# Cross-attention, scan and experts on eight cores: four score banks and one bank for all context sums

## The diff under test

Scores rotate over four banks, and all sums lie in `pv_ps`. A head's first sum now waits for the normalisation of the head before it, not of the one two before. The sums run 14 chunks behind the scores, two more than before, so two more chunks are left behind the last slot. Exponentials and shifts of four chunks stand at other banks, the last two pieces in the slot after. The q projection moves from bank 3 to 4, the k fold from 4 to 6, the output projection from 3 to 4, the v projection from 1 to 2, the turn of the context from 6 to 7. GpSimd splits `wvo` of head 0 before it scales `wout`. The diff, cut to its core:

```diff
         def pv_bank(i):
-            return (pv_ps[:] if i % 2 == 0 else sc_ps[:, 3])[:, 0:2 * CTX].rearrange("p (h e) -> p h e", h=2)
+            return pv_ps[:, 0:2 * CTX].rearrange("p (h e) -> p h e", h=2)
...
             for i in range(NKV):
+                if 1 <= i:
+                    split_wvo(i - 1)
                 if i == 1:
...
-                if 1 <= i:
-                    split_wvo(i - 1)
...
-                if bank >= 3:
-                    pe.wait_ge(copied, bank - 2)
+                if bank >= 4:
+                    pe.wait_ge(copied, bank - 3)
...
-                        if i >= 2:
-                            pe.wait_ge(ctxn_ok, i - 1)
+                        if i >= 1:
+                            pe.wait_ge(ctxn_ok, i)
...
                 for b in range(2 * NB):
                     bank_scores(i, b)
                     if i >= 2:
-                        if b == 1 and i >= 3:
-                            project_v(i - 3)
-                        if b == 6:
+                        if b == 2:
+                            if i >= 3:
+                                project_v(i - 3)
+                            spread_top(i - 1)
+                        if b == 6 and i < LAST:
+                            fold_k(i + 1)
+                        if b == 7:
                             turn_context(i - 2)
-                        if b == 2:
-                            spread_top(i - 1)
                         context_sums(1)
                         if b == 1:
                             turn_top(i - 1)
                         context_sums(1)
...
+                        if b == 4:
+                            if i < LAST:
+                                project_q(i + 1)
+                            if i >= 3:
+                                project_out(i - 3)
...
                 if i == 1:
-                    context_sums(6)
+                    context_sums(4)
...
-            context_sums(3)
+            context_sums(4)
+            turn_top(LAST)
             project_v(LAST - 2)
-            context_sums(1)
-            turn_top(LAST)
             context_sums(2)
             spread_top(LAST)
             project_out(LAST - 2)
-            context_sums(4)
+            context_sums(6)
             fold_wvo()
...
@@ ScalarE
-                    if b == (1, 3)[i > 0] and i < LAST:
+                    if b == (1, 3, 4)[min(i, 2)] and i < LAST:
                         take_q(i + 1)
-                    if i >= 1 and b in EXP_AT[i == 1]:
-                        exponentials(i - 1, PIECE * EXP_AT[i == 1].index(b), PIECE)
+                    if b == (5, 6)[i > 1] and 1 <= i < LAST:
+                        high_qk(i + 1)
+                    if i >= 1 and b in (4, 6):
+                        exponentials(i - 1, PIECE * (b // 2 - 2), PIECE)
+                    if i >= 2 and b in (0, 2):
+                        exponentials(i - 2, PIECE * (b // 2 + 2), PIECE)
...
@@ VectorE
                 for b in range(1, 7):
-                    if b == (4, 6)[i > 0] and i < LAST:
+                    if b == 4 and i == 0:
+                        low_qk(1)
+                    raise_top(i, b)
+                    if b == 1 and i >= 2:
+                        shift_scores(i - 2, 3 * PIECE, PIECE)
+                    if b == 2 and i >= 3:
+                        low_v(i - 3)
+                    if b == 5 and i >= 2:
+                        take_context(i - 2)
+                    if b == (5, 6)[i > 1] and 1 <= i < LAST:
                         low_qk(i + 1)
-                    raise_top(i, b)
-                    if b == 1 and i >= 3:
-                        low_v(i - 3)
-                    if b == 4 and i >= 2:
-                        take_context(i - 2)
-                    if i >= 1 and b in SHIFT_AT[i == 1]:
-                        shift_scores(i - 1, PIECE * SHIFT_AT[i == 1].index(b), PIECE)
-
+                    if i >= 1 and b in (3, 5, 6):
+                        shift_scores(i - 1, PIECE * (3, 5, 6).index(b), PIECE)
+
+            shift_scores(LAST - 1, 3 * PIECE, PIECE)
```

More of the change, by code:

```diff
@@ L33 @@
 PIECE = 4
-SHIFT_AT, EXP_AT = ((2, 3, 4, 6), (3, 4, 5, 6)), ((3, 4, 5, 7), (4, 5, 6, 7))
 CTX = P + 1
@@ L256, in last_turn @@
         def last_turn(h):
-            return turned_ps[:, 0:P] if h == 0 else pv_ps[:, 0:P]
+            return turned_ps[:, 0:P] if h == 0 else sc_ps[:, 0, 0:P]
         def pv_bank(i):
-            return (pv_ps[:] if i % 2 == 0 else sc_ps[:, 3])[:, 0:2 * CTX].rearrange("p (h e) -> p h e", h=2)
+            return pv_ps[:, 0:2 * CTX].rearrange("p (h e) -> p h e", h=2)
         def hT_bank(c):
@@ L422, in bank_scores @@
                     pe.wait_ge(ctxT_low, b // 2 + 1)
-                if bank >= 3:
-                    pe.wait_ge(copied, bank - 2)
+                if bank >= 4:
+                    pe.wait_ge(copied, bank - 3)
                 for c in range(2):
-                    dst, chunk = sc_ps[:, bank % 3, c * 2 * P:(c + 1) * 2 * P], slice((2 * b + c) * P, (2 * b + c + 1) * P)
+                    dst, chunk = sc_ps[:, bank % 4, c * 2 * P:(c + 1) * 2 * P], slice((2 * b + c) * P, (2 * b + c + 1) * P)
                     last = split_products(dst, ctxT_hi[:, chunk], ctxT_lo[:, chunk], qk_hi[:, i % 2], qk_lo[:, i % 2], True, True)
@@ L432, in turn_top @@
                 pe.wait_ge(topped, i + 1)
-                if i >= 3:
-                    pe.wait_ge(outT_ok, i - 2)
+                if i >= 2:
+                    pe.wait_ge(outT_ok, i - 1)
                 for h in range(2):
@@ L528, in slot @@
                         context_sums(1)
-                    if i == 1:
-                        if b == 2:
+                        if b == 4:
[3 more added lines that the diff above has]
+                                project_out(i - 3)
+                    else:
+                        if b == 2 and i == 1:
                             turn_top(0)
-                        if b == 3:
+                        if b == 3 and i == 1:
                             spread_top(0)
-                    if i < LAST:
-                        if b == (1, 3)[i > 0]:
+                        if b == (1, 3)[i]:
                             project_q(i + 1)
-                        if b == (3, 4)[i > 0]:
+                        if b == (3, 4)[i]:
                             fold_k(i + 1)
-                    if b == 3 and i >= 3:
-                        project_out(i - 3)
                 if i == 1:
-                    context_sums(6)
+                    context_sums(4)
             pe.wait_ge(const_ok, 1)
@@ L746, in copy_scores @@
                     t = 2 * b + c
-                    last = nc.scalar.activation(st[i % 3][:, t], sc_ps[:, (NB * 2 * i + b) % 3, c * 2 * P:(c + 1) * 2 * P], ACT.Identity,
+                    last = nc.scalar.activation(st[i % 3][:, t], sc_ps[:, (NB * 2 * i + b) % 4, c * 2 * P:(c + 1) * 2 * P], ACT.Identity,
                                                 bias=pen[:, t:t + 1], scale=SCALE)
@@ L809, in _ @@
                 for b in range(2 * NB):
-                    if b == (4, 6)[i > 0] and i < LAST:
-                        high_qk(i + 1)
-                    if b == 7 and i >= 2:
-                        high_outT(i - 2)
+                    if b == 0 and i >= 3:
+                        high_outT(i - 3)
+                    if b == 4 and i == 0:
+                        high_qk(1)
                     copy_scores(i, b)
-                    if b == 1 and i >= 3:
+                    if b == 2 and i >= 3:
                         high_v(i - 3)
@@ L818, in _ @@
                         take_below(i - 1)
-                    if b == (1, 3)[i > 0] and i < LAST:
+                    if b == (1, 3, 4)[min(i, 2)] and i < LAST:
                         take_q(i + 1)
-                    if i >= 1 and b in EXP_AT[i == 1]:
-                        exponentials(i - 1, PIECE * EXP_AT[i == 1].index(b), PIECE)
+                    if b == (5, 6)[i > 1] and 1 <= i < LAST:
[4 more added lines that the diff above has]
+                        exponentials(i - 2, PIECE * (b // 2 + 2), PIECE)
+            high_outT(LAST - 2)
+            exponentials(LAST - 1, 2 * PIECE, PIECE)
             high_v(LAST - 2)
+            exponentials(LAST - 1, 3 * PIECE, PIECE)
             take_below(LAST)
@@ L996, in _ @@
                 if i >= 1:
+                    raise_top(i - 1, 7)
+                    pair_top(i - 1)
                     if i >= 3:
                         low_outT(i - 3)
-                    raise_top(i - 1, 7)
-                    pair_top(i - 1)
                     pair_max(i - 1)
@@ L1004, in _ @@
                 for b in range(1, 7):
-                    if b == (4, 6)[i > 0] and i < LAST:
-                        low_qk(i + 1)
-                    raise_top(i, b)
-                    if b == 1 and i >= 3:
-                        low_v(i - 3)
-                    if b == 4 and i >= 2:
-                        take_context(i - 2)
```

(16 more changed lines are left out.)

## The computation

```python
scores = jnp.einsum('bhtd,bhsd->bhts', q, k) / scale
scores = jnp.where(mask, scores, -jnp.inf)
attn = jax.nn.softmax(scores, axis=-1)
out = jnp.einsum('bhts,bhsd->bhtd', attn, v)
return out @ Wo
```

## The kernel as it stood

| what | value |
|---|---|
| median of 3 runs | 185.95 us (185.79 to 197.08) |
| profiled execution | 184.05 us, span of its slowest core 182.3 us |
| spans of the 8 cores | 179.2 to 182.3 us |
| busy share of the span | PE 93%, DVE 67%, ACT 61%, POOL 21% |
| PE busy, 64 to 76 us, 76 to 88 us, 88 to 100 us | 12.00, 12.00, 12.00 us |
| PE busy, 36 to 52 us; granted clock there | 12.73 of 16.00 us; 0.89 |
| w_sb (2992 KB): issued, us to landing | at 15.60 us, 22.8 us |
| wqk_sb of head 3: issued, landed | at 35.60 us, 40.27 us |
| ScalarE copy of 128x256 out of PSUM (`take_below`) | 0.37 us |
| VectorE normalisation of one head (L961, L966) | 0.16 us and 0.42 us |

### Profiler output for the unedited kernel

The page is one execution under the profiler, slowest core; times in us unless marked ns, Lnnn a source line. Parts: engine busy times, 40 slices in busy tenths (PEclk is TensorE's granted clock), DMA queues, the critical chain, the costliest instruction groups (busy, mean ns, idle before and its releaser), DMA issues.

```text
span 182.3 us, 3669 instructions; the slowest of 8 cores (179.2 to 182.3 us)
## 1 busy us (share of the span) xinstructions
PE 169.3 (93%) x1421; PEld 156.3 (86%) x1421; DVE 122.0 (67%) x226; ACT 111.1 (61%) x239; POOL 38.5 (21%) x48
## 2 busy tenths in 40 slices
PE   5979999929999999999999999999969999999991
PEld 5869899929999999999999999999969997996550
DVE  0459899674668677797767786778967725674541
ACT  2259878716865768657776758676574520595630
POOL 2152029733000600230050006003500011141100
PEclk9999999996999999999999999999999999999999
DMA  5995399843000030030004000200200791000000
GB/s 127 209 289 189 91 336 339 313 166 135 8 4 0 14 133 0 0 120 27 0 0 149 0 2 2 74 0 4 61 11 0 253 365 76 0 4 2 4 0 7
DMA packets 5524, 16.01 MB, mean 88 GB/s; under 512 B 772, under 2 KB 1796, under 8 KB 5124
## 3 DMA queue, kind: packets, MB, share of 16 engines
q1 hardware_dynamic: 5332, 15.46, 26.4%
q10 hardware_dynamic: 176, 0.33, 0.5%
HBM read 15.76 MB, written 0.03 MB: 87 GB/s over the span
## 4 chain that ended last, share of the span: by engine, by line
PE 67%; DMA 9%; SPq 7%; DVE 5%; POOL 5%; issue 3%; ACT 1%; DVEq 0%; ACTq 0%
PE sc_ps L463 15%; PE pv_ps L463 10%; DMA wout<-in_wout_t 7%; PE sc_ps L380 6%; PE sc_ps L382 5%; PE sc_ps L381 5%; SPq L278 4%; POOL wout L348 3%; PE misc_ps L407 3%; DMA wqk_sb<-in_wqk 3%; PE sc_ps L512 2%; PE sc_ps L720 2%; PE sc_ps L606 2%; PE tr_ps L443 1%; PE misc_ps L414 1%
## 5 line engine op out<-in xcount | busy, mean ns | idle before, releaser
L380 PE MATMUL sc_ps<-qk_hi,ctxT_hi 128*128 128x256 f32 x128 | 41.3, 323 | 0.8 <-DVE qk_lo L923 0.8
L382 PE MATMUL sc_ps<-qk_hi,ctxT_lo 128*128 128x256 f32 x128 | 36.3, 284 | 0.0
L381 PE MATMUL sc_ps<-qk_lo,ctxT_hi 128*128 128x256 f32 x128 | 36.1, 282 | 0.0
L380 PEld LDWEIGHTS sc_ps<-qk_hi,ctxT_hi 128*128 128x128 f32 x128 | 24.5, 191 | 2.0 <-DVE qk_lo L923 1.7
L326 POOL TENSOR_TENSOR wvo_hi<-wvo_sb,zero 128x640 fp32r<-128x640 f32 x7 | 10.1, 1449 | 76.0 <-PE tr_ps L382 71.9
L381 PEld LDWEIGHTS sc_ps<-qk_lo,ctxT_hi 128*128 128x128 f32 x128 | 24.4, 191 | 0.3
L382 PEld LDWEIGHTS sc_ps<-qk_hi,ctxT_lo 128*128 128x128 f32 x128 | 24.2, 189 | 0.0
L747 ACT ACTIVATE s_even<-sc_ps,pen 128x256 f32<-128x256 f32 x48 | 19.6, 479 | 4.7 <-PE sc_ps L382 4.4
L747 ACT ACTIVATE s_odd<-sc_ps,pen 128x256 f32<-128x256 f32 x48 | 19.8, 484 | 4.0 <-PE sc_ps L382 3.9
L935 DVE TENSOR_TENSOR upper<-upper,s_even 128x512 f32<-128x512 f32 x18 | 15.0, 832 | 5.3 <-ACT s_even L747 4.8
L935 DVE TENSOR_TENSOR upper<-upper,s_odd 128x512 f32<-128x512 f32 x18 | 14.4, 801 | 4.9 <-ACT s_odd L747 4.7
(11 more groups left out here) (240 smaller groups left out, 327.1 us busy)
## 6 DMA issues: line engine op xcount, KB each, us to landing
w_sb<-in_w SPq DMA_DIRECT2D x1, 3072.0 KB, 12.4
w_sb<-in_w SPq DMA_DIRECT2D x1, 2992.0 KB, 22.8
wvo_sb<-in_wvo SPq DMA_DIRECT2D x8, 320.0 KB, 2.9
wqk_sb<-in_wqk SPq DMA_DIRECT2D x7, 320.0 KB, 3.4
win<-in_win_t SPq DMA_DIRECT2D x1, 1288.0 KB, 15.2
ctxT_raw<-in_ctx_t SPq DMA_DIRECT2D x4, 256.0 KB, 8.6
wout<-in_wout_t SPq DMA_DIRECT2D x1, 512.0 KB, 12.0
wqk_sb<-in_wqk ACTq DMA_DIRECT2D x1, 320.0 KB, 4.4
```

The source lines that it names most:

```text
L380: nc.tensor.matmul(dst, w_hi, x_hi, start=begins, stop=False)
L381: nc.tensor.matmul(dst, w_hi, x_lo, start=False, stop=False)
L382: return nc.tensor.matmul(dst, w_lo, x_hi, start=False, stop=ends)
```

## Timing with the edit

Run time went up by 2.9%.

The changed kernel is slower: the ratio of its time to that of the kernel before is 1.029, with a 95% interval of 1.022 to 1.036. A second set of runs on another chip gave 1.026 (1.014 to 1.037). Some executions ran with the cores of a die at a lower clock; they are in a median such as the 196.57 us of the changed kernel (190.20 to 204.98), and not in the ratios, for which its times are 190.20 and 190.91 us.

The account below looks back on a forecast made before the run. The prediction took TensorE to set the pace between 52 and 134 us. From 185.95 us it took off 1.2 us of waiting and added a 2.6 us wait, about 187.3 us, with a range of 183.0 to 191.5 us.

Parts of the forecast that it names:

- The mechanism: In each of six slots, a head's first sum waits for the one bank until VectorE has normalised the previous head.
- Its size: The added wait for the normalised head: 0.4 to 0.9 us in each of six slots, taken as 2.6 us in all.
- The sum: Over the whole kernel: 185.95 us, less 1.2 us of waiting, plus 2.6 us of added wait, about 187.3 us.
- a fourth bank lets the engines drift: In the six slots, the reason for taking 2.6 us of added wait from a span of 2.4 to 5.4 us.
- TensorE waits for nothing, so the fourth bank has no wait to remove: Between 52 and 134 us, TensorE is busy 12.00 of 12.00 us in middle stages, so a fourth score bank removes nothing.
- The weights of head 3: TensorE's 3.3 us wait for these weights shrinks through earlier issue and later asking; together about 1.2 us less waiting.
- The tail "about even": Behind the last slot, two chunks more and a reordered start were expected to come out about even.
- The gain of 1.2 us at the start: At head 3's weights: 0.5 us from earlier issue, 1.6 us from later asking, less 0.9 us for two chunks.
- The likeliest verdict, within 2%: For the whole kernel's time, a change within 2% was given a chance of 0.56.
- the 30% for slower: For the whole kernel's time, slower by over 2% was given a chance of 0.30.

Follow-up runs that it names:

- run 28: Not a run or kernel: "run" is a verb here, as the sums run 28 chunks, or 14 banks, behind the scores.

## Review

### Why the prediction was right or wrong

**The main cause, which the runs show.** The changed kernel is 2.9% slower (1.022 to 1.036) because in each of six slots (a slot is the stretch in which the scores of one head are made) TensorE waits for VectorE to normalise a finished head before it may reuse the one bank of sums: 8.8 us on the slowest core, 8.2 to 9.5 us on all. The normalisation stands behind a running maximum, and in five of the six slots that maximum runs beside GpSimd's split of the weights wvo into high and low parts and takes 1.95 us instead of 0.69 us. With the normalisation alone moved ahead of that maximum the wait was gone and the ratio 1.001 (0.997 to 1.005). With GpSimd's work alone taken out of these slots the wait fell to 1.1 to 3.2 us and the ratio to 0.993 (0.987 to 0.999), beside 1.026 for the changed kernel on the same chip. With the banks alone put back, so that the sums again use two, that wait was gone and the ratio 1.016 (1.011 to 1.021); what is left there is a wait of 0.67 us a slot for qk_lo, the low part of the folded k. In slots 3 to 6 VectorE makes it in an unbroken row of work behind the same held maximum.

**The mechanism was right.** The prediction said that one bank adds a wait in six slots, for a normalisation queued behind ScalarE's copy and VectorE's maximum of bank five. It is there, six times. In slot 2, where GpSimd does nothing beside that maximum, the wait is 1.25 us, as ScalarE's exponentials came late and its copy of bank five behind them (an earlier maximum in that slot had taken 1.70 us beside GpSimd); in slots 3 to 6 it is 1.4 us each, in slot 7 1.85 us.

**Its size was the step that failed.** The sum took the maximum at 0.7 to 1.18 us, the wait at 0.4 to 0.9 us a slot, and then 2.6 us for all six slots, on the ground that a fourth bank lets the engines drift. Measured were 1.25 to 1.9 us a slot and 8.8 us in all. Two things were mis-sized. First, the maximum: 0.69 us alone, 1.95 us beside GpSimd. The trace of the kernel before had it already, a maximum of 1.97 us at 94.60 us beside the POOL operation at 94.46 us; I had priced it from a line of 1.18 us, another slot's, without asking why it was not 0.69 us; that one too ended 0.56 us after a GpSimd operation (126.00 to 128.10 us). Second, no drift shows: the wait is 1.41 or 1.42 us in each of slots 3 to 6. That it cannot show, because the dependence runs through TensorE's own last sums in the same slot, is argued from the code and not shown. With GpSimd's work taken out and the maximum at 0.69 us, the wait was 0.15 us a slot in slots 3 to 6 and 2.1 us in all on the slowest core (1.1 to 3.2 us by core), against the 2.6 us of the sum. So the collision, absent from the sum, is what made the loss.

**"TensorE waits for nothing, so the fourth bank has no wait to remove"** was half right. The rows of busy time hid small waits, since a matmul's modelled end covers a short gap behind it. The lines of its weight load (PEld) show them in the kernel before:

```profile
PEld tr_ps L436 <- DVE top L942: 1.7, 7, 0.5
PEld sc_ps L380 <- DVE qk_lo L923: 1.7, 5, 0.9
```

(The maximum of a head is `top`.) In the changed kernel each of the two is left with one wait (2.8 us for top behind the last slot, 0.9 us for qk_lo). Its slot of 17.82 us less the wait of 1.42 us is 16.40 us, against 16.88 us before: about half a us a slot came back, which the prediction had not counted. The same subtraction gives 16.41 us with the normalisation moved ahead (16.64 less 0.23), 16.41 us without GpSimd's work (16.56 less 0.15), and 16.51 us with the banks put back to three for scores and two for sums under the new order (17.18 less 0.67). So most of the half us seems to come with the new order, and at most 0.1 us with the fourth score bank; no run tried either alone.

**The weights of head 3.** The prediction gave 1.2 us less waiting: 0.5 us for the earlier issue, behind a 2992 KB transfer, 1.6 us for asking one bank later, less 0.9 us for two chunks of sums no longer made before it. On the core that had waited 3.3 us the wait went, but only three of the eight cores had waited at all (1.7, 3.3 and 1.3 us), and asking later delays the others: the q projection of head 3 starts at 40.58 us on the mean of the cores, against 38.99 us before. This term failed too. With the split moved ahead alone, in the kernel before, the weights landed about 3 us earlier on one core and no earlier on the two others where both landings can be read (38.8 and 39.1 us before, 39.0 and 39.1 us then); GpSimd's split ran beside VectorE's first maxima (1.57 and 1.87 us for 0.69 us), and the q projection of head 3 started on average where it had, at 39.0 us. At the spread of the maximum in slot 3 the changed kernel is ahead only on the one core with the long wait (54.51 to 53.52 us between the slowest cores); on the mean of the eight it is 1.1 us behind (52.14 to 53.22), with two chunks less summed and the 1.25 us wait of slot 2 already in it. The prediction had read one core's wait as the kernel's.

**The tail "about even".** It cost more. From the spread in slot 7 to the end the kernel with the normalisation moved ahead took 61.5 us, the kernel before 60.3 us: two chunks of sums more (0.9 us; 28 chunks are left behind the last slot, 26 before, as the sums run 28 chunks, or 14 banks, behind the scores, and not the 14 chunks told of the change), and a wait of 2.5 us for the last top, where the kernel before waited 1.4 us for outT_lo, the low part of a turned head, and 0.3 us for top. These 1.2 us take back what that kernel gains earlier, 0.3 us on the mean of the cores up to slot 3 and 1.0 us in the four slots after it, which agrees with its ratio of 1.001.

**The sum.** Predicted +1.4 us, within 2%; measured about +5 us. The range of 183.0 to 191.5 us held the times of 190.20 and 190.91 us. The wrong term was above all the wait: 2.6 us for 8.8 us. The gain of 1.2 us at the start did not come either, and the half us a slot that came back was not in the sum. The likeliest verdict, within 2%, was missed by it, and the 30% for slower held what happened.

### What to carry to other kernels

When two stages share a buffer, price the release of the buffer as a chain through the order of the engine that releases it, and put the releasing operation first in that order: here one moved line was worth 2.8% (1.029 to 1.001). Take the price of each link from a line in the same neighbourhood, and where a duration varies (0.69, 1.18, 1.95 us for one shape), find out what ran beside the long ones before using any of them. Moving a colliding operation helps only if the engine has slack at the new place; holding GpSimd's split back cut one wait from 8.8 to 1.7 us, put up another of 4.4 us, and the slot stayed at 17.76 us. Read a wait on all cores before counting on its removal: here the 3.3 us for weights stood on the slowest core, and on the mean of the eight the start became 1.1 us longer.

### What the runs showed of the hardware

In these runs VectorE's operations with two inputs in SBUF did not slow down a little beside GpSimd's tensor operations, they stood still. The maximum (128x512, 0.69 us) began at 97.11 us, while a GpSimd operation ran from 96.97 to 98.52 us, and ended at 99.06 us, 0.54 us behind it. Operations on PSUM went through in the same company: the reciprocal of pv_ps took 0.17 us and the product of pv_ps with rz 0.42 us within a GpSimd operation from 93.70 to 95.25 us, the same as without one.

It can also be GpSimd that stands: where VectorE's shift began first, at 100.30 us, and took its usual 1.22 us, GpSimd's operation on 128x640 that began at 100.56 us took 2.07 us, against 1.25 us where VectorE left it alone.

The Trainium skill, "SBUF — State Buffer", section "Who interferes with whom", states that a VectorE instruction with two SBUF inputs contends with a GpSimd instruction that reads SBUF. It calls the ports that the two share an exclusive lock, for which the order of issue decides who blocks. An instruction of VectorE with at most one SBUF input, outside its two-port modes, does not contend, by the same section of the Trainium skill. The traces agree in all three, with the numbers above.

After the wait of 1.85 us in slot 7 on the slowest core, TensorE's granted clock was 0.50, the lower of its two levels (1.2 GHz), between 136 and 138 us, and 0.72 between 136 and 140 us; before the wait it was 1.00. The eight matmuls of sums behind the wait, from 134.41 us, took 1.75 us, against 1.05 us at full clock:

```profile
136.00:140.00 4.00, 4.00 (x28) 4.00 (x28) 2.68 (x5) 2.69 (x5) 0.00 (x0) 0.72 0.00 0
```

Between 130 and 150 us the granted clock was 0.91 on five of the eight cores and 1.00 on three (spans of 185.7, 186.1 and 188.4 us); before it was 0.95 on four and 1.00 on four. All eight cores had the same wait of 1.85 us, so no row says why the clock fell on some. It adds to the loss on some cores and is not its cause: the three with 1.00 are slow as well.
